# A twelve-sublayer decoder on one core: ten stages between barriers put into one block

### Which function is being tuned?

```python
x = _layernorm(x + _L0_attn_ref(x, ...), axis=-1)
x = _layernorm(x + _L0_xattn_ref(x, ctx_768, ...), axis=-1)
x = _layernorm(x + _L0_ffn_ref(x, ...), axis=-1)
...
x = _layernorm(x + _L3_ffn_ref(x, ...), axis=-1)
```

### What does the change do?

All ten stages go into one block. A stage's engine functions are recorded and called later, engine by engine. PE, ACT and SP take the stages in turn. On POOL and DVE a stage's function is a generator that stops twice: after its first work (rounding of the first weights and inputs) and ahead of its last work (the last batch's rstd and normalization); the first work of the new stage is issued ahead of the last work of the old one. In place of the barrier, ACT, POOL and some DVE and SP functions begin with a wait for PE's last product of the old stage (`products_done`), and PE waits, ahead of each transposition of X, until that batch is normalized (`x_from.wait`). The first two small transfers of L3_attn (rel_emb, buckets) wait for nothing and stand on SP directly behind the four weight transfers that L2_ffn's part issues.

First orders also change. In L0_attn and L1_attn the transposition stands ahead of the offset products, and the rounding of x ahead of the offsets. In L0_ffn the first expert's up weights are rounded in four pieces of 128 columns of each quarter (128x4x128) and PE waits for one piece at a time. All later experts' low parts take the same strided pieces. In L2_ffn and L3_ffn the last pair of batches is transposed after the logits of the first three, and first up products stand ahead of its logits. In L3_ffn the first up weights are rounded in four pieces, and the memsets for the sorting stand behind the first roundings. The context's padding is a memset of all 128 rows instead of 64. No product, transfer or rounding is added or left out.

```diff
+class Stage:
...
+    def __exit__(self, *_):
+        self.bases = [s.base for s in self.g.signals]
+        self.g.stages.append(self)
+
+    def recall(self):
+        for s, base in zip(self.g.signals, self.bases):
+            s.base = base
...
+    def gpsimd(self, part):
+        self.pool = part
...
+def in_turn(stages, part_of, eng):
+
+    for stage in stages:
+        stage.recall()
+        part_of(stage)(eng)
+
+
+def overlapped(stages, part_of, eng):
+
+    tail = None
+    for stage in stages:
+        stage.recall()
+        part = part_of(stage)(eng)
+        next(part)
+        if tail:
+            tail[0].recall()
+            for _ in tail[1]:
+                pass
+            stage.recall()
+        next(part)
+        tail = stage, part
+    for _ in tail[1]:
+        pass
+
+
+def products_done(eng, g, last):
+
+    if last is not None:
+        eng.wait_ge(g.filled[last].sem, g.filled[last].base)
...
+def staged(parts, order, tail):
+
+    for at, k in enumerate(order):
+        if at == 1:
+            yield
+        if at == tail:
+            yield
+        next(parts[k], None)
+    for part in parts:
+        for _ in part:
+            pass
+    if tail is None:
+        yield
+
+
+def run(g, shared, programs, order, last, pool_tail, dve_tail):
 
 
     follow([p.places() for p in programs], order)
-    with nc.Block() as block:
+    with Stage(g) as block:
...
         @block.gpsimd
         def _(pool):
-            follow([p.gpsimd(pool) for p in programs], order)
+            return staged([p.gpsimd(pool) for p in programs], order, pool_tail)
 
         @block.vector
         def _(dve):
-            follow([p.vector(dve) for p in programs], order)
+            return staged([p.vector(dve) for p in programs], order, dve_tail)
+    g.last_bank = shared.bank(last)
...
@@ -1270,11 +1372,10 @@
 
         @block.gpsimd
         def _(pool):
+            products_done(pool, g, last_bank)
             if ctx:
-
                 for cs in m_.cs:
-                    nc.gpsimd.memset(cs[C - P:P, S:2 * S], 0.0).then_inc(g.ctx_padded.sem, 1)
-                pool.wait_ge(g.ctx_padded.sem, g.ctx_padded.base + 2)
+                    nc.gpsimd.memset(cs[:, S:2 * S], 0.0).then_inc(g.ctx_padded.sem, 1)
...
@@ -1294,7 +1395,10 @@
             if ctx:
                 context_low(0)
             low(*pieces[2])
+            yield
             for s in range(STEPS + 1):
+                if s == STEPS - (not ctx):
...
             def transpose_x(b):
+                x_from.wait(pe, b)
                 to = claim(("xT", b))
...
                 e, c = unit(i)
-                if c == 0 and f == 0:
-                    up_pieces(pe, e)
+                if c == 0:
+                    up_pieces(pe, e, f)
                 if e == 0 and f == 0:
...
 
+            def first_up_high(f):
+                nc.scalar.activation(up_piece_of(m_.upH[0], f), up_piece_of(raw[0][:, 0:2048], f), ACT.Copy).then_inc(g.up_high.sem, 1)
...
@@ -2686,8 +2837,11 @@
                 pool.wait_ge(g.var_ready.sem, g.var_ready.base + c + 1)
                 nc.gpsimd.tensor_tensor(g.rstd[:, 4 * c:4 * c + 4], g.vare[:, 4 * c:4 * c + 4], g.mhalf[:, 0:4], ALU.pow).then_inc(g.rstd_ready.sem, 1)
 
-            for q in range(4):
-                up_piece(0, q)
+            products_done(pool, g, last_bank)
+            up_piece(0, 0)
+            yield
+            for f in range(1, 4):
+                up_piece(0, f)
...
+            rstd_of(PAIRS - 2)
+            yield
+            rstd_of(PAIRS - 1)
 
         @block.vector
         def _(dve):
-            chained = [0]
+            chained = g.chained
 
...
@@ -1615,8 +1723,6 @@
             u.add(key, banks[ring[0] % len(banks)])
             ring[0] += 1
 
...
@@ -1628,6 +1734,8 @@
             t = at_batch(s, 0)
             if t is not None:
                 misc(("xT", t))
+                if t == 0 and bias:
+                    misc("bias")
             for j in range(2):
                 t = at_batch(s, QK_AT[j])
...
                 to = claim(("lg", c))
                 at = 0
                 for k in range(2):
-                    for w_, x_ in ((m_.gateH, g.xH), (m_.gateH, g.xL), (m_.gateL, g.xH)):
+                    for w_, x_ in ((m_.gateH, xH), (m_.gateH, xL), (m_.gateL, xH)):
                         mm = nc.tensor.matmul(to[:E, :], w_[:, k * E:(k + 1) * E], x_[:, k * T + c * 512:k * T + (c + 1) * 512],
                                               start=(at == 0), stop=(at == 5))
                         at += 1
                 done(("lg", c), mm)
+
+            for c in range(PAIRS - 1):
+                transpose_x(c)
+            pe.wait_ge(g.w_split.sem, g.w_split.base + 1)
+            for c in range(PAIRS - 1):
+                logits_of(c)
+            transpose_x(PAIRS - 1)
             up_of(0)
+            logits_of(PAIRS - 1)
+            up_of(1)
 
             to = claim("tokens")
             for c in range(PAIRS):
...
+            low(SHARED)
+            yield
             nc.gpsimd.tensor_scalar(m_.hide[:, :], g.ident[:, 0:E], NEG, None, ALU.mult).then_inc(g.pool_step.sem, 1)
             nc.gpsimd.memset(m_.others[:, :], 0.0).then_inc(g.pool_step.sem, 1)
-            pool.wait_ge(g.w_high.sem, g.w_high.base + 1)
-            nc.gpsimd.tensor_tensor(m_.gateL[:, :], gate, m_.gateH[:, :].bitcast(F32), ALU.subtract).then_inc(g.w_split.sem, 1)
...
+                    ready = Ready(g.x_done, 1)
                     p = narrow(n, scope, scope, order[n + 1])
-                    run(nc, shared, [p], [0] * p.steps)
+                    run(g, shared, [p], [0] * p.steps, (order[n], ("o", B - 1)), p.steps - 3, p.steps - 3)
+                    g.x_from = ready
                     n += 2
                 elif order[n] == "L1_attn":
                     with ExitStack() as early:
                         first = narrow(n, scope, early)
...
                 else:
                     alone(n, scope)
                     n += 1
+        with nc.Block() as block:
+            @block.sync
+            def _(sp):
+                in_turn(g.stages, lambda stage: stage.sp, sp)
+
+            @block.tensor
+            def _(pe):
+                in_turn(g.stages, lambda stage: stage.pe, pe)
+
+            @block.scalar
+            def _(act):
+                in_turn(g.stages, lambda stage: stage.act, act)
+
+            @block.gpsimd
+            def _(pool):
+                overlapped(g.stages, lambda stage: stage.pool, pool)
+
+            @block.vector
+            def _(dve):
+                overlapped(g.stages, lambda stage: stage.dve, dve)
 
```

More of the change, by code:

```diff
@@ L1032, in attention64 @@
     bcast_ready, emb_ready = g.bcast_loaded.base, g.bias_loaded.base
-    with nc.Block() as block:
+    last_bank, x_from, ready = g.last_bank, g.x_from, Ready(g.x_done, 1)
+    with Stage(g) as block:
         @block.sync
@@ L1815, in one_head, with offsets @@
                 projected(("q", b), "q", o_.xTH, o_.xTL)
-        if bias:
-            pe.wait_ge(g.bias_loaded.sem, ready)
+        def offsets():
+            pe.wait_ge(g.cols_loaded.sem, columns_ready)
             to = claim("bias")
@@ L1893, in tensor @@
                 done(("xT", t), mm)
+                if t == 0 and bias:
+                    offsets()
             for j in range(2):
@@ L2493, in experts_dense @@
     tok = lambda a: a.rearrange("p (t e) -> p t e", e=E)
-    with nc.Block() as block:
+    last_bank, x_from, ready = g.last_bank, g.x_from, Ready(g.x_done, 2)
+    with Stage(g) as block:
         @block.sync
         def _(sp):
+            products_done(sp, g, last_bank)
+            x_from.wait(sp, B - 1)
             prefetch(nc, g, sp, n + 1)
@@ L2860, in split @@
         eng.wait_ge(sig.sem, sig.base + j + 1)
-    with nc.Block() as block:
+    last_bank, x_from, ready = g.last_bank, g.x_from, Ready(g.x_done, 1)
+    with Stage(g) as block:
         @block.sync
         def _(sp):
+            products_done(sp, g, last_bank)
+            sp.wait_ge(g.routed.sem, g.routed.base)
             for j in range(NU):
@@ L3290, in sources, with transpose_x @@
                 done("source", mm)
-            for c in range(PAIRS):
+            def transpose_x(c):
+                x_from.wait(pe, 2 * c + 1)
                 for k in range(2):
@@ L3447, in _, with first_up_low @@
         def _(pool):
+            products_done(pool, g, last_bank)
+            pool.wait_ge(g.w_high.sem, g.w_high.base + 1)
+            nc.gpsimd.tensor_tensor(m_.gateL[:, :], gate, m_.gateH[:, :].bitcast(F32), ALU.subtract).then_inc(g.w_split.sem, 1)
+            def first_up_low(f2):
+                up_split(pool, g.up_high, 0, f2)
+                out, src, h_ = (first_piece(a, f2) for a in (m_.upL[0], raw[0][:, 0:2048], m_.upH[0]))
+                nc.gpsimd.tensor_tensor(out, src, h_.bitcast(F32), ALU.subtract).then_inc(g.up_low.sem, 1)
+            first_up_low(0)
+            yield
+            for f2 in range(1, 4):
```

(15 more changed lines are left out.)

307 lines of the change are left out of this document (207 added, 100 removed).

### Where does the old version spend its time?

How to read it: one execution, slowest core, us unless ns; L and a number is a source line. 1 busy time by engine, 2 the same in 40 slices (tenths; PEclk the granted TensorE clock), 3 DMA queues, 4 the chain that set the end, 5 groups by cost and what they waited for, 6 DMA issues and landing times. The chain is left out here.

```text
span 3364.7 us, 60083 instructions
## 1 busy us (share of the span) xinstructions
PE 3081.5 (92%) x23977; PEld 2613.8 (78%) x23977; DVE 1882.7 (56%) x3913; ACT 1716.8 (51%) x3727; POOL 1531.7 (46%) x1165
## 2 busy tenths in 40 slices
PE   6997999999798898898997989799997999979997
PEld 5676888888676566898665877678886888879997
DVE  4764222222566465686553764467765666655555
ACT  4763333332266554564664653356665666535555
POOL 0123344434212775586234551133334444439996
PEclk8998999999899999899997999899999999999999
DMA  1002000100000010342001000110001000026673
GB/s 66 3 12 78 22 20 19 38 1 1 23 3 23 1 51 1 127 177 94 3 3 44 9 34 18 39 51 1 1 1 38 5 6 4 1 87 222 221 220 98
DMA packets 49827, 156.98 MB, mean 47 GB/s; under 512 B 9338, under 2 KB 29470, under 8 KB 37136
## 3 DMA queue, kind: packets, MB, share of 16 engines
q1 hardware_dynamic: 45808, 142.91, 12.3%
q0 software_dynamic: 3744, 10.23, 1.0%
HBM read 142.07 MB, written 10.26 MB: 45 GB/s over the span
## 5 line engine op out<-in xcount | busy, mean ns | idle before, releaser
L1304 POOL TENSOR_TENSOR prob<-prob,inv 128x512 f32<-128x512 f32 x320 | 331.3, 1040 | 401.7 <-DVE inv L1356 392.4
L1194 ACT ACTIVATE prob<-banks,nmax 128x256 f32<-128x256 f32 x640 | 296.7, 473 | 154.1 <-DVE nmax L1350 154.0
L2683 POOL TENSOR_TENSOR hL<-product,hH 128x512 fp32r<-128x512 f32 x128 | 165.7, 1294 | 321.2 <-ACT hH L2630 321.2
L2728 DVE TENSOR_TENSOR product<-banks,silu 128x512 f32<-128x512 f32 x128 | 88.6, 692 | 388.1 <-PE banks L2554 332.8
L2289 DVE TENSOR_REDUCE nmax<-banks 128x4 f32<-128x1024 f32 (+1 forms) x192 | 217.5, 1133 | 151.2 <-PE banks L1871 83.4
L2622 ACT ACTIVATE silu<-banks 128x512 f32<-128x512 f32 x128 | 76.5, 598 | 367.5 <-PE banks L2554 367.3
L1350 DVE TENSOR_REDUCE nmax<-banks 128x2 f32<-128x512 f32 x320 | 215.3, 685 | 20.5 <-PE banks L1173 16.1
L2554 PE MATMUL banks<-xH,upH 128*128 128x512 f32 x512 | 201.9, 394 | 5.8 <-POOL upL L2670 5.8
L2554 PE MATMUL banks<-xL,upH 128*128 128x512 f32 x512 | 201.5, 394 | 0.0
L2554 PE MATMUL banks<-xH,upL 128*128 128x512 f32 x512 | 199.7, 390 | 0.0
L1094 PE MATMUL bank<-ident,prob 128*128 128x128 f32 x1280 | 166.7, 273 | 6.3 <-POOL prob L1304 6.3
(11 more groups left out here) (622 smaller groups left out, 11024.0 us busy)
## 6 DMA issues: line engine op xcount, KB each, us to landing
W<-in_L_ffn_experts SPq DMA_DIRECT2D x80, 1024.0 KB, 6.1
W<-in_L_ffn_experts SPq DMA_DIRECT2D x8, 1536.0 KB, 8.0
slots_y<-W SPq DMA_DIRECT2D x23, 256.0 KB, 6.2
W<-strips SPq DMA_DIRECT2D x4, 768.0 KB, 7.4
W<-in_L_ffn_experts SPq DMA_DIRECT2D x9, 256.0 KB, 4.7
X<-in_x SPq DMA_DIRECT2D x1, 2048.0 KB, 8.4
cs<-in_ctxT SPq DMA_DIRECT2D x16, 128.0 KB, 2.3
W<-in_L_ffn_experts SPq DMA_DIRECT2D x1, 2048.0 KB, 7.8
```

What stands on the lines that cost most here:

```text
L1194: ins = nc.scalar.activation(m_.prob[p % 2][:, e * 512 + j * S:e * 512 + (j + 1) * S], bank(key)[:, j * S:(j + 1) * S], ACT.Exp, bias=m_.n ...
L1304: nc.gpsimd.tensor_tensor(pr, pr, m_.inv[:, slot(p, e):slot(p, e) + 2].unsqueeze(2).to_broadcast([P, 2, S]), ALU.mult)\
L2683: nc.gpsimd.tensor_tensor(m_.hL[:, at], m_.product[s % 2][:, :], m_.hH[:, at].bitcast(F32), ALU.subtract).then_inc(g.h_low.sem, 1)
L2728: nc.vector.tensor_tensor(m_.product[s % 2][:, :], bank(("u", s))[:, :], m_.silu[s % 2][:, :], ALU.mult)\
```

### What were the times without the change?

| | |
|---|---|
| three runs | 3370.93, 3364.60, 3373.39 us; median 3370.93 |
| the profiled execution's own time | 3366.96 us |
| its span, first to last instruction | 3364.7 us |
| mean granted TensorE clock | 0.962 of full speed |
| busy share of the span | PE 92%, DVE 56%, ACT 51%, POOL 46% |

### What was predicted before the run?

PE, busy 92% of the span, was taken to set the time, with idle stretches at stage boundaries. Ten terms summed to 52.5 us, giving 3314.5 from the profiled execution or 3318.4 from the median; 3317 was taken, range 3303 to 3337.

### What happened to the run time?

New time over old: 0.9836, so faster.

The changed kernel took 3313.3 us (median of 4 runs, 3310.85 to 3318.78), the kernel before 3369.71 (4 runs). The ratio is 0.9836, 95% interval 0.9817 to 0.9855: 56 us faster, and 3317 with a range of 3303 to 3337 had been forecast. The profiled execution took 3315.04 us with a span of 3313.2 and a granted clock of 0.969.

What follows compares the result with a forecast made beforehand.

Steps and rivals of the forecast that it cites:

- L0_ffn, 10.5: L0_xattn to L0_ffn: first up products 9.9 us earlier, plus 0.6 us for a clock that has not fallen; 10.5 us.
- The csL chains, 5.6 and 3.3: Into L2_xattn and L3_xattn: the chain memset, context transfer, csH, csL begins at PE's last product; 5.6 and 3.3 us.
- the strips, 8.6: L2_ffn to L3_attn: buckets' transfer already done, strips' products run from the old stage's last product; 8.6 us.
- L2_ffn and L3_ffn, 7.6 and 7.4: Into L2_ffn and L3_ffn: 24 of 32 transpositions and three of four logits move ahead of the last X; 7.6 and 7.4 us.
- L2_attn, 3.0: L1_ffn to L2_attn: of 8.2 us lacking, less than half of the first pause is won; 3.0 us.
- L1_attn, 4: L0_ffn to L1_attn: the by_slot chain ends some 6 us earlier, the lower clock gives 2 back; 4 us.
- That cost: DVE and POOL in each other's way: 1.07 us per boundary, two or three on the path, inside the terms' rounding.
- Tails did come later: Rival: new head work makes the last X and rstd late; gain 35 to 45 us, 3323 to 3335 us; chance 0.20.
- The clock rose: Rival: clock stays at 1.00 at more boundaries; gain 60 to 65 us, 3303 to 3308 us; chance 0.10.
- the barriers go and little else: Rival: PE still waits for the same operands at the boundaries; gain 21 to 25 us, 3343 to 3347 us; chance 0.10.
- The strided pieces: Rival: slower, as L0_ffn's other 28 upL pieces could take up to 3.2 us each; 1.25 taken; chance 0.04.

Runs made afterwards that it cites:

- barriers back: The changed kernel with each of its ten stages in a block of its own again, new first orders kept; 3363.57 us.
- tails first: The changed kernel in one block, but GpSimd and VectorE finish the old stage before they begin the new one; 3347.14 us.
- Long heads: The changed kernel with all four first pieces of upL, not one, ahead of the old tail's rstd at L0_ffn and L3_ffn; 3328.95 us.

### Why was the prediction right?

- **The method.** Each boundary read at a named product, with what stands last in front of it. All ten terms are within 1 us of the measured (table), L1_attn's only at the product that I chose afterwards; the sum is 3.2 low. By whole stages the sum is 48.6 to 51.5, 1 to 4 us under the forecast, and single terms are further off, L2_attn most.
- **L0_ffn, 10.5 (9.8).** Right: the first part, 9.9 us, is the 9.8 measured at the product; the 0.6 for the clock shows only in the whole stage, 11.3 to 11.4. With the barriers back, waiting for one piece brings 5.7.
- **The csL chains, 5.6 and 3.3 (5.5, 4.3), and the strips, 8.6 (8.9).** Chains that move as a whole with the time at which they may begin. The 14.13 us from the strips' products to their use are 14.1 in the changed kernel (2114.40 to 2128.52). With tails first, where the copy stands behind the last normalization, this boundary lost 8.1.
- **L2_ffn and L3_ffn, 7.6 and 7.4 (7.9, 8.1).** Right: the first down product comes 11.0 us after the last X (1986.68), 11.5 had been said. One reading in it was wrong: the 2.24 us for 16 transpositions are not all at a clock of 1.00, since the clock rose during them; in the changed kernel 16 take 1.91 us, and 8 take 1.03 where 1.1 was counted.
- **L2_attn, 3.0 (3.5 at the product, 0.7 to 1.0 in the stage).** The forecast took it that what is won at the first products stays won. Here it did not.
- **L1_attn, 4 (4.4): a right size for a wrong reason.** The step "I move its end by some 6 us only, ... which gives 2 back" failed. by_slot ended 16.9 us after the last product before and 17.1 after; it did not move. What won 4.4 us is the order alone (4.5 with the barriers back): with xTL ahead of by_slot the 12 Q products run during the wait, not behind it. The ramp's copy, near the end of the chain, did begin 2.4 us earlier, not 6, and took 2.6 us longer beside GpSimd's memsets. That 4 was forecast and 4.4 came is luck.
- **That cost was mis-sized.** I allowed 1.07 us a meeting and "two or three". One copy lost 4.3 us (4.63 for 0.29; 1.7 of it already in the kernel before) and one normalization 1.6 (2.95 for 1.37). The sum was not hurt, because at L1_attn the new order made up for it; how many other such meetings lie on PE's path was not counted.
- **The rivals.** Tails did come later: the last normalization ends later after the last product at all eight boundaries that have one, by 0.2 us at L2_ffn and L3_ffn, 1.9 at L0_ffn, 3.7 at L1_attn and 7.1 at L2_xattn, and no transposition of PE waits for it. Long heads show how near that is. The clock rose by 0.007 only. That the barriers go and little else would have been true with tails first: 23.4 us of gain against the 21 to 25 worked out, though only the sum agrees (5.1 us at L1_attn where none was expected, 3 at L2_ffn and L3_ffn each where 6 were). The strided pieces took 1.27 to 1.34 us each, 1.29 in the median, where 1.25 was taken and 1.29 was the time before.

### What carries over to other kernels?

Read a stage boundary at the first products that nothing holds up, and follow the chain before them; a barrier's own wait is only its first link. Removing it brings little where queues still finish the old stage first: here the new stage's short first work, put ahead of the old tail, brought 32 of 56 us, and putting in a few microseconds too much cost 11. A gain at a boundary counts only if a later wait does not take it back, so look one wait further, and then at the length of the whole stage.

### What did the runs show of the hardware?

One VectorE copy from SBUF to SBUF took 0.29 us with GpSimd idle (0.30 in a third kernel), 2.00 us beside the last two of a row of memsets and 4.63 us beside a split and four memsets. A normalization of four tiles took 1.37 to 1.38 alone, 2.95 beside two memsets and additions, 5.28 beside three splits and 5.87 beside a split and four memsets.

Who was waited for differs between the last two. Beside the memsets a single instruction lost to the whole row: the copy of 4.63 us ended 0.1 us after the fourth memset (877.83), and the first tile of the normalization of 5.87 us took 4.91 us and also ended 0.15 us after the fourth (876.34), the other three 0.40 each. Beside the three splits (5.28) each tile lost to one: the first three took 1.34, 1.34 and 2.42 us, each to 0.15 us after the end of one split, the fourth 0.40. The Trainium skill, SBUF — State Buffer, section "Who interferes with whom", says that copies, casts and tensor_scalar can take the port pair which VectorE shares with GpSimd, and that whoever holds it keeps it for a whole instruction. The trace agrees on which instructions suffer, and beside the splits on the length; beside a row of memsets it shows a loss of up to five instructions.

The granted clock in the stretches above follows PE's pauses. At L0_ffn it was 0.62 in the stretch with pauses of 4.10 and 5.78 us and 1.00 where these had become 0.53 and 1.19. With long heads it was 0.57 of full speed in six busy microseconds after a pause of 3.34 us that came behind pauses of 0.53 and 1.19. Of the two levels, 2.4 and 1.2 GHz, that is mostly the lower.
